# One-hots a step earlier, the sum and the reciprocal of a step behind them, and the transposes last in the step, in the sixteen sorting steps of passes 0 and 1

## The chip, the core and the metric

The kernel runs on one core of one Trainium2 chip. The metric is device time in microseconds (us) of one execution, start to end; lower is better. The program is written by hand for five engines (TensorE, VectorE, ScalarE, GpSimd, SyncE), each with its own stream of instructions in program order, and the streams meet only at semaphores.

## What is computed

`x` is 8 x 32 x 512 (batch, channels, points) and `ctx_4096` gives three coordinates to each of the 8 x 512 points. Each point gets four sort keys (two Morton, two Hilbert), so each batch element has four orders of its 512 points. Two graph layers follow, then a channel mixing, an attention with sigmoid scores and a gated feed-forward part. The graph layers are what this case is about:

```python
inds_sorted = _sorted_indices(coords.transpose(0, 2, 1))      # 4 orders of the points
inds_list = [_window_inds(s) for s in inds_sorted]            # windows of k = 10 along each order
...
neigh = gather(feats, inds)
gf = concatenate([broadcast(center), neigh - center], axis=-1)
...
scores = einsum('bihd,bjhd->bhij', qh, qh) / sqrt(headdim)    # 10 x 10 per point and head
attn = softmax(scores, axis=-1)
out = einsum('bhij,bjhd->bihd', attn, qh).reshape(B * N, k, total)
fused = out @ W_lin.T + b_lin
...
h1 = einsum('oc,bnkc->bonk', W_conv1, g1)
h1 = _lrelu(_instance_norm(h1, (2, 3)))
feats1 = h1.max(axis=-1)                                       # layer 2 runs on feats1
```

## The kernel before

**Passes and steps.** Work on the graph layers goes in four passes (`PASSES`), p = 0 to 3: layer 1 for batch elements 0 to 3 and 4 to 7, then layer 2 for the same halves. A pass has 43 steps (`STEPS`), t = 0 to 42; a step takes G = 12 points, that is 120 rows (12 points x 10 neighbours) of 4 batch elements at once. The steps are a software pipeline over the engines, written out by hand. Every engine runs `pipeline(...)`, which calls its `step(p, t, k)` and then the extra work planned behind that step (`inserts`). `behind(stage, p, t, k)` calls a stage for an earlier step.

**One step on each engine, in program order, before the change** (k = t mod 2 chooses the buffer):

- GpSimd: `form_x` of step t+1 (neighbour minus centre, into `xq`, L638), then `normalise` of step t-1 (`at` = `ex` times `rs`, L656), which waits for the reciprocal.
- TensorE: `scores` of step t (a mask matmul L1102 and 8 matmuls from `xq` L1110), `turn` of step t-2 (4 transposes of `at`, L1123; waits for `normalise`), `products` of step t-3 (L1135; waits for ScalarE's copy `atT`), then inserts.
- ScalarE: `exponentials` of step t (`ex` from `dif`, L853; waits for VectorE's `dif` and for `normalise` of step t-2), `factors` of step t-2 (the copy `atT`, L861), then inserts.
- VectorE: `exp_sum` of t-1 (`sm`, L1483), `score_max` of t (`mx`, L1472), `exp_factor` of t-1 (the reciprocal `rs`, L1490), `output_add` of t-4 (`ys`, L1503), `score_dif` of t (`dif`, L1478), `output_stats` of t-4 (`bst`, L1511), `output_max` of t-4 (`ymax`, L1516), then inserts.
- SyncE: issues the load of a slot of `val` per step, and other loads and stores between them.

**Sorting is done as inserts.** While pass p runs, `prepare(q, j)` for q = p + 1, j = 0 to 32, stands behind steps t = 7 + j. The points are put in order by matmuls with one-hot matrices: VectorE makes, for j = 0 to 15, four one-hots of 128 x 512 f16 (L1371, a comparison of `iota` with a column of `ranks`), into slot n % 8 of `perm`. TensorE uses them in `sort` (8 matmuls, L898) at j + 3, that is behind its step t = 10 + j. Passes 0 and 1 make them (for q = 1 and 2) behind steps 7 to 22; pass 2 loads the matrices that pass 0 had written to DRAM (`perm_out`, 512 KB each, issued by SyncE in pass 0 at t = 9 + j). A one-hot that reuses a slot waits for the sort eight before it, and for `perm_out` of that slot. Other inserts of `prepare` on VectorE: `fT_low` at j = 2 (L1287) and the low part of the sorted features at j = 8, 12, 16, 20 (L1379, a subtraction of two SBUF tensors, 128 x 528). On TensorE: transposes at j = 0 and `centre` matmuls with 512 f32 columns at j = 1 and 2 (in pass 1 also at j = 4 and 5).

**Buffers that tie steps together.** `xq`, `ex`, `at`, `atT`, the score banks and the banks of the transposes are double: `form_x` of step s waits for the scores of s-2, `scores` of s for `dif` of s-2, `exponentials` of s for `normalise` of s-2.

```python
def exp_factor(p, t, k):
    s = STEPS * p + t
    dve.wait_ge(S["sum_done"], s + 1)
    freed(dve, s, "a_ready")
    v.reciprocal(rs[0:ROWS, k, :], sm[0:ROWS, k, :]).then_inc(S["r_ready"], 1)
```

Of the kernel before, what the change touches and what calls it, by code (L numbers as in the profile page):

```python
# [17 lines left out]
B, C, N = 8, 32, 512  # L18
BH = 4
HALVES = B // BH  # L20
M = 4
# [3 lines left out]
NT = N // 128  # L25
# [8 lines left out]
STEPS = -(-N // G)  # L34
# [8 lines left out]
PASSES = [(u, l) for l in range(2) for u in range(HALVES)]  # L43
# [55 lines left out]
def build(nc, d):  # L99
    ctx = ExitStack()  # L100
    with ctx:
        def sb(name, shape, dt):
            return ctx.enter_context(nc.sbuf_tensor(name, shape, dt))

        def sem(name):
            return ctx.enter_context(nc.semaphore(name))
# [18 lines left out]
        iota = sb("iota", [128, N], F16)  # L125
# [26 lines left out]
        ranks = sb("ranks", [128, M * B * NT], F32)  # L152
# [37 lines left out]
        perm = take(2 * M * NT * N, F16).rearrange("p (s m r) -> p s m r", s=8, r=N)  # L190
# [10 lines left out]
        def staging(v):  # L201
            return vst[v if v < UNITS[0] else v % 2]
# [44 lines left out]
        def spread(v, n):  # L247
# [3 lines left out]
        S = {name: sem(name) for name in (  # L251

            "coords x_in consts masks fold_in operands_zeroed key_rows_in weights first_consts points_in chunk_out chunk_in split_out split_in rows_in0 rows_in1 rows_in2 rows_in3 "
            "bind_in ffn_w alpha_ready bound frep0 frep1 stored "

            "scales_ready scales_psum chunks_done chunks_h_done chunk_h_in split_done own_psum own_ready cmp_ready act_counted low_ready dve_counted ranked "

            "folded fold_taken folded_low masked_w zeroed keys_zeroed "

# [23 lines left out]
                eng.wait_ge(S[name], count[0])  # L283
            return link

        def pipeline(eng, p, step, lag, inserts):

            for t in range(STEPS + (lag if p == len(PASSES) - 1 else 0)):
                step(p, t, (p + t) % 2)
                if t < STEPS:  # L290
                    for work in inserts.get(t, ()):
                        work()

        def behind(stage, p, t, k):

            if 0 <= t < STEPS:
                stage(p, t, k)
            elif t < 0 < p:
                stage(p - 1, STEPS + t, k)
# [30 lines left out]
        def spare_work(p, first, prepare, after):  # L330

            plan = {t: list(work) for t, work in first.items()}
            if p + 1 < len(PASSES):
                for j in range(PREP):
                    plan.setdefault(7 + j, []).append(lambda j=j: prepare(p + 1, j))
            else:
                for j in range(AFTER):
                    plan.setdefault(11 + 2 * j, []).append(lambda j=j: after(0, j))  # L340
            return plan
# [536 lines left out]
        def _(pe):  # L878
# [148 lines left out]
            for c in range(3):  # L1027
                ins = nc.tensor.matmul(bank[7][:, 2 * c:2 * c + 2], to_points[:, 128 * c:128 * c + 128], cs[:, 0:5:4],
                                       start=True, stop=True)
# [3 lines left out]
            for l in range(2):  # L1033
# [3 lines left out]
                for m in range(M):  # L1037
                    slot = PERMS[l].index(m)
                    ins = nc.tensor.matmul(bank[0][C * m:C * m + C, 0:O], wlin[l][:, 4 * C + slot:8 * C:4],
                                           wconvT[l][:, 0:O], start=True, stop=True)  # L1040
# [42 lines left out]
            for a in range(2):  # L1083
                ins = nc.tensor.transpose(bank[0][:, 64 * a:64 * a + 64], split_rows[:, a, :], ident[0:64, 0:64])
# [54 lines left out]

            def step(p, t, k):  # L1140
                behind(scores, p, t, k)
                behind(turn, p, t - 2, k)
                behind(products, p, t - 3, 1 - k)

            pe.wait_ge(S["folded_low"], 2)
            for p in range(len(PASSES)):
                pipeline(pe, p, step, 3, spare_work(p, {}, prepare, after))


            pe.wait_ge(S["ffn_w"], 16 * 8)  # L1150
# [20 lines left out]
        def _(dve):  # L1171
            v = nc.vector
# [39 lines left out]
            for x, y, to in ((5, 8, 12), (6, 7, 13), (6, 8, 14)):  # L1212
                ins = v.tensor_tensor(c1(to), c1(x), c1(y), ALU.mult)
# [8 lines left out]
            for c in range(3):  # L1222
                ins = v.tensor_scalar(xyz[:, c, :], xyz[:, c, :], scales[:, 2 * c:2 * c + 1],
                                      scales[:, 2 * c + 1:2 * c + 2], ALU.subtract, ALU.mult)
# [51 lines left out]
            for u in range(HALVES):  # L1276
                link(v.bn_stats(bst[:, u, 0, :], X[:, u, :]))
                ins = v.bn_aggr(mv[:, u, :], bst[:, u, 0, :])
            to_root(ins)
            inverse_root(2)  # L1280
            for u in range(HALVES):
                ins = v.tensor_scalar(FX[:, u, :], X[:, u, :], mv[:, u, 0:1], rstd[:, u:u + 1], ALU.subtract, ALU.mult)
# [3 lines left out]
            def fT_low(q):  # L1286
                v.tensor_tensor(fT[:, 1, :], bank[6][:, :], fT[:, 0, :], ALU.subtract).then_inc(S["fT_lo"], 1)  # L1287
# [7 lines left out]
            for bit in range(BITS - 1, 0, -1):  # L1295
# [12 lines left out]
                if bit in (7, 6):  # L1308
                    l = 7 - bit
# [11 lines left out]
            for w in range(3):  # L1321
                ins = v.tensor_tensor(H[w], H[w], t2, XOR)
# [17 lines left out]
            for j in range(H0, 2 * B):  # L1340
                i, slot, half = j - H0, j % 4, j % 2
                dve.wait_ge(S[f"rows_in{slot}"], 16 * (i // 4) + 16)
                for nt in range(NT):
                    dve.wait_ge(S["low_ready"], NT * i + nt + 1)
                    c, r = NT * j + nt, 2 * B * NT + NT * j + nt
                    ins = v.scalar_tensor_tensor(low_dif[:, 4 * half + nt, :], key_rows[:, slot, 0, :],  # L1346
                                                 own[:, 0, c:c + 1], low_dif[:, 4 * half + nt, :],
                                                 ALU.subtract, ALU.is_lt, accum_out=ranks[:, r:r + 1])
# [5 lines left out]
                .then_inc(S["ranked"], 1)  # L1354
            dve.wait_ge(S["ranked"], 1)

            def prepare(q, j):
                u, l = PASSES[q]
                par = q % 2

                if j < NT * BH and q < 3:

                    b, nt = j // NT, j % NT
                    n = NT * BH * q + j
                    if n >= 8:
                        dve.wait_ge(S["sorted_psum"], n - 7)
                    if NT * BH + 8 <= n < 2 * NT * BH + 8:
                        dve.wait_ge(S[f"perm_out{n % 8}"], 16 * ((n - NT * BH) // 8))
                    for m in range(M):
                        r = (m * B + BH * u + b) * NT + nt  # L1370
                        ins = v.tensor_scalar(perm[:, n % 8, m, :], iota[:, :], ranks[:, r:r + 1], None, ALU.is_equal)  # L1371
                    ins.then_inc(S["onehot"], 1)
                if j == 2 and q:
                    dve.wait_ge(S["fT_hi"], q + 1)
                    fT_low(q)
                for b in range(BH):
                    if j == 8 + NT * b:
                        dve.wait_ge(S["sorted_sb"], 3 * (BH * q + b + 1))
                        v.tensor_tensor(s_hl[:, b, 1, :], Sx[par][:, b, :], s_hl[:, b, 0, :], ALU.subtract)\  # L1379
                            .then_inc(S["sorted_low"], 1)  # L1380
                        if q == 0 and b >= 2:
                            dve.wait_ge(S["sorted_low"], b + 1)
                            for h in range(HEADS):
                                ins = v.tensor_scalar(keys[0][:, b, 1, h, :], s_hl[:, b, 1, :], headmask[:, h:h + 1], None, ALU.mult)
                            if b == BH - 1:
                                ins = v.tensor_scalar(keys[0][:, b, 0, 3, :], s_hl[:, b, 0, :], headmask[:, 3:4], None, ALU.mult)
                            ins.then_inc(S["key_lo"], 1)
                if q == 0 and j == PREP - 1:
                    for i in (3, 4):
                        pos, hs = unit_of(0, i)  # L1390
                        rows = pos.stop - pos.start
                        dve.wait_ge(S["unit_psum"], i + 1)
                        v.tensor_scalar(staging(i)[0:rows, :], bank[FIRST_UNIT_BANK[i]][0:rows, :], 1.0 / W_SCALE, None, ALU.mult)\
                            .then_inc(S["unit_dve"], 1)
# [67 lines left out]
                        ffn_store(0)  # L1462

            for j in range(PREP):
                prepare(0, j)
            def score_columns(k):
                return by_head(bank[k][0:ROWS, 0:BH * COLS])
# [58 lines left out]

            def step(p, t, k):

                behind(exp_sum, p, t - 1, 1 - k)
                behind(score_max, p, t, k)  # L1530
                behind(exp_factor, p, t - 1, 1 - k)
                behind(output_add, p, t - 4, k)
                behind(score_dif, p, t, k)
                behind(output_stats, p, t - 4, k)
                behind(output_max, p, t - 4, k)

            def binding_scales(a):

# [7 lines left out]
            for p in range(len(PASSES)):  # L1546
                first = {3: [lambda p=p: variance(p - 1)], FINISH_AT: [lambda p=p: finish(p - 1)]} if p else {}
                if p == len(PASSES) - 1:
                    for a in range(3):
                        first[6 + a] = [lambda a=a: binding_scales(a)]  # L1550
                pipeline(dve, p, step, 4, spare_work(p, first, prepare, after))
            variance(len(PASSES) - 1)
            finish(len(PASSES) - 1)
            for j in range(AFTER):
# [30 lines left out]
```

## Time and profile before

| | |
|---|---|
| time, median of 3 runs | 689.97 us (685.54 to 692.06) |
| the profiled execution | 691.33 us, of which its span is 689.5 us |
| busy in the span | PE 522.4 us (76%), DVE 598.7 (87%), ACT 336.5 (49%), POOL 385.3 (56%) |
| first step of pass 0 to first step of pass 1, by their `mx` | 134.77 to 261.41 us |
| one-hots of L1371 in passes 0 and 1 | 32 groups of 4, from 151.0 to 340.5 us |
| granted TensorE clock, mean | 0.839 |

In the profile PE is TensorE's matmuls, DVE is VectorE, ACT is ScalarE, POOL is GpSimd. Times in rows of a timeline count from the start of the span. A busy share is no limit by itself: what ends last in each stretch must be read from the waits. The granted clock is 1.00 at 2.4 GHz and 0.50 at 1.2 GHz; a mean between them says how the stretch is divided.

### The profile page before, as it was taken

Reading aid. Unit: us, or ns where it says so; the run is one execution under the profiler, and the core shown is the slowest. Engines: PE = TensorE matmul, PEld = TensorE weight load, DVE = VectorE, ACT = ScalarE, POOL = GpSimd, SP = SyncE. Lnnn points to the kernel's source line nnn. Section 1 sums busy time; section 2 is a strip of 40 time slices with the busy share of each in tenths; the row PEclk is TensorE's granted clock in tenths of the full one; section 3 lists DMA queues with packets and bytes.
Section 4 is the critical chain, followed back from the end, with each engine's and each line's share of the span. In section 5 each row is a group of like instructions: output and inputs, shape, how many; then the busy total and the mean of one; then the engine's idle time right before and its main releaser. Section 6 shows DMA issues by size and latency. Waiting matters only on the chain.

```text
span 689.5 us, 15689 instructions
## 1 busy us (share of the span) xinstructions
PE 522.4 (76%) x5088; PEld 327.4 (47%) x5088; DVE 598.7 (87%) x1893; ACT 336.5 (49%) x729; POOL 385.3 (56%) x458
## 2 busy tenths in 40 slices
PE   2777756487857877786787779887975989888877
PEld 2523321254434654433455455455753656665655
DVE  7885899689999889999997898998899799989752
ACT  7469976543554534433355454454444253444242
POOL 9131790274446668444476766665675999655100
PEclk9989997876689979788699889999896755977879
DMA  3102612315432530110026374714514411110000
GB/s 77 22 1 45 170 44 62 90 48 177 155 159 77 97 65 20 45 41 14 11 40 142 103 239 138 233 38 96 144 47 152 129 45 29 33 29 27 11 1 30
DMA packets 45352, 53.94 MB, mean 78 GB/s; under 512 B 8032, under 2 KB 34984, under 8 KB 45248
## 3 DMA queue, kind: packets, MB, share of 16 engines
q1 hardware_dynamic: 36108, 46.68, 24.5%
q10 hardware_dynamic: 8320, 6.19, 3.0%
q8 instruction: 40, 0.66, 0.4%
q0 software_dynamic: 848, 0.11, 0.2%
q14 instruction: 36, 0.29, 0.1%
HBM read 29.74 MB, written 15.56 MB: 66 GB/s over the span
## 4 chain that ended last, share of the span: by engine, by line
DVE 39%; issue 19%; POOL 15%; PE 11%; DMA 8%; ACT 4%; SPq 3%; DVEq 0%; POOLq 0%; ACTq 0%
DVE arena L1371 7%; DMA value_scratch<-cen 6%; POOL xq L638 6%; POOL at L656 6%; DVE dif L1478 4%; DVE sm L1483 4%; DVE arena L1346 4%; DVE rs L1490 3%; DVE bst L1511 3%; DVE ys L1503 2%; PE bank L965 2%; DVE ymax L1516 2%; PE bank L1123 2%; SPq L397 2%; PE bank L1135 1%
## 5 line engine op out<-in xcount | busy, mean ns | idle before, releaser
L656 POOL TENSOR_TENSOR at<-ex,rs 120x336 f32<-120x336 f32 x172 | 130.5, 759 | 183.1 <-DVE rs L1490 181.8
L853 ACT ACTIVATE ex<-dif 120x336 f32<-120x336 f32 x172 | 83.1, 483 | 268.8 <-DVE dif L1478 263.9
L638 POOL TENSOR_TENSOR xq<-arena 128x480 f16<-128x480 f32 x172 | 178.0, 1035 | 26.5 <-ACT arena L729 20.3
L1123 PE MATMUL bank<-ident,at 120*84 120x120 f32 x688 | 124.5, 313 | 61.3 <-POOL at L656 60.1
L1135 PE MATMUL bank<-atT,val 84*32 84x120 f32 (+1 forms) x1376 | 106.4, 318 | 21.9 <-ACT atT L861 14.5
L1123 PEld LDWEIGHTS bank<-ident,at 120*84 120x84 f32 x688 | 76.7, 140 | 78.3 <-POOL at L656 75.8
L1110 PE MATMUL bank<-arena,xq 128*128 128x84 f16 x1376 | 99.2, 225 | 11.1 <-DMA arena<-arena 5.6
L1483 DVE TENSOR_REDUCE sm<-ex 120x16 f32<-120x336 f32 x172 | 85.1, 495 | 23.6 <-ACT ex L853 23.4
L1472 DVE TENSOR_REDUCE mx<-bank 120x16 f32<-120x336 f32 x172 | 85.6, 497 | 20.2 <-PE bank L1110 20.1
L1110 PEld LDWEIGHTS bank<-arena,xq 128*128 128x128 f16 x1376 | 87.8, 111 | 29.5 <-POOL xq L638 7.1
L861 ACT COPY atT<-bank 84x480 f32<-84x480 f32 x172 | 92.3, 537 | 1.5 <-PE bank L1123 1.5
L1135 PEld LDWEIGHTS bank<-atT,val 84*32 84x32 f32 (+1 forms) x1376 | 57.3, 139 | 66.2 <-ACT atT L861 49.2
L1478 DVE TENSOR_TENSOR dif<-bank,mx 120x336 f32<-120x336 f32 x172 | 84.6, 492 | 0.0
L1371 DVE TENSOR_SCALAR arena<-iota,ranks 128x512 f16<-128x512 f16 x192 | 78.4, 472 | 0.2 <-DVE ranks L1353 0.2
L1511 DVE BATCH_NORM_STATS2 bst<-ys 128x6 f32<-128x120 f32 (+1 forms) x258 | 62.7, 270 | 0.1
L1102 PE MATMUL bank<-inner_mask,rows_ind 128*128 128x336 bf16 x168 | 61.9, 368 | 0.3 <-DVE dif L1478 0.3
L898 PE MATMUL bank<-arena,fT 128*32 128x512 f16 x512 | 47.2, 449 | 16.8 <-DVE arena L1371 13.7
L1061 PE MATMUL bank<-arena 128*128 (+1 forms) x192 | 47.8, 397 | 15.6 <-ACT bank L830 11.1
L830 ACT ACTIVATE bank<-bank 128x512 f32<-128x512 f32 x96 | 55.5, 578 | 8.1 <-PE bank L1061 8.1
L1516 DVE TENSOR_REDUCE ymax<-ys 128x12 f32<-128x120 f32 (+1 forms) x172 | 55.1, 320 | 0.0
L613 POOL TENSOR_SCALAR arena<-arena,own 128x512 f32<-128x512 f32 x32 | 33.1, 1051 | 28.1 <-DMA arena<-split_scratch 28.1
L1503 DVE TENSOR_TENSOR ys<-bank,z 128x120 f32<-128x120 f32 (+1 forms) x172 | 48.5, 282 | 0.4 <-PE bank L1135 0.4
(199 smaller groups left out, 658.7 us busy)
## 6 DMA issues: line engine op xcount, KB each, us to landing
perm_scratch<-arena SPq DMA_DIRECT2D x16, 512.0 KB, 3.3
arena<-perm_scratch SPq DMA_DIRECT2D x16, 512.0 KB, 5.3
val<-value_scratch SPq DMA_DIRECT2D x86, 84.0 KB
arena<-split_scratch SPq DMA_DIRECT2D x8, 512.0 KB, 5.4
val<-value_scratch SPq DMA_DIRECT2D x86, 42.0 KB
arena<-arena SPq DMA_DIRECT2D x48, 66.0 KB
value_scratch<-fT ACTq DMA_DIRECT2D x11, 256.0 KB, 5.2
value_scratch<-cen ACTq DMA_DIRECT2D x11, 256.0 KB, 4.6
```

What stands on the lines that cost most here:

```text
L638: ins = g.tensor_tensor(out, src, cen, ALU.subtract)
L656: g.tensor_tensor(by_head(at[0:ROWS, k, :]), by_head(ex[0:ROWS, k, :]), spread(heads(rs[0:ROWS, k, :]), SPAN), ALU.mult).then_inc(S["a_rea ...
L853: nc.scalar.activation(ex[0:ROWS, k, :], dif[0:ROWS, k, :], ACT.Exp, scale=HEAD_SCALE)\
L861: nc.scalar.copy(atT[:, k, :], bank[2 + k][0:COLS, 0:BH * ROWS]).then_inc(S["aT_sb"], 1)
L1110: ins = nc.tensor.matmul(sc[:, COLS * b:COLS * b + COLS], xq[:, k, ROWS * b:ROWS * b + 128], keys[par][:, b, a, :, G * t:G * t + SPAN], st ...
L1123: ins = nc.tensor.transpose(bank[2 + k][0:COLS, ROWS * b:ROWS * b + ROWS], at[0:ROWS, k, COLS * b:COLS * b + COLS], ident[0:ROWS, 0:ROWS])
L1135: ins = nc.tensor.matmul(bank[Y_BANK[k]][r:r + O, c:c + ROWS], val[:, s % SLOTS, O * b:O * b + O], atT[:, k, ROWS * b:ROWS * b + ROWS], st ...
L1371: ins = v.tensor_scalar(perm[:, n % 8, m, :], iota[:, :], ranks[:, r:r + 1], None, ALU.is_equal)
L1472: v.tensor_reduce(heads(mx[0:ROWS, k, :]), score_columns(k), AX.X, ALU.max).then_inc(S["mx_done"], 1)
L1478: v.tensor_tensor(by_head(dif[0:ROWS, k, :]), score_columns(k), spread(heads(mx[0:ROWS, k, :]), SPAN), ALU.subtract).then_inc(S["d_ready"], 1)
L1483: v.tensor_reduce(heads(sm[0:ROWS, k, :]), by_head(ex[0:ROWS, k, :]), AX.X, ALU.add).then_inc(S["sum_done"], 1)
L1511: v.bn_stats(bst[:, g, bass.ds(t, 1), :], ys[:, k, ROWS * g:ROWS * g + real])
```

## The change

In the steps t = 6 to 21 of passes 0 and 1 (`sorting(p, t)`):

- VectorE: `exp_sum` of t-1 goes from the head of the step to behind `output_max`; `exp_factor` of t-1 (the reciprocal) goes behind all inserts of the step (`close`). The one-hots stand in the plan one step earlier (6 + j for 7 + j) and behind the rest of `prepare` of that step.
- TensorE: `turn` of t-2 goes from between `scores` and `products` to behind the inserts (`close`).

GpSimd, ScalarE and SyncE keep their programs. In all other steps the order of each engine is the same, except that step 22 has no one-hots and step 6 has. No instruction is added or removed.

```diff
--- before.py
+++ after.py
@@ -283,13 +283,19 @@
                 eng.wait_ge(S[name], count[0])
             return link
 
-        def pipeline(eng, p, step, lag, inserts):
+        def pipeline(eng, p, step, lag, inserts, close=None):
 
             for t in range(STEPS + (lag if p == len(PASSES) - 1 else 0)):
                 step(p, t, (p + t) % 2)
                 if t < STEPS:
                     for work in inserts.get(t, ()):
                         work()
+                if close and t < STEPS and sorting(p, t):
+                    close(p, t, (p + t) % 2)
+
+        def sorting(p, t):
+
+            return p < 2 and 6 <= t < 6 + NT * BH
 
         def behind(stage, p, t, k):
 
@@ -1139,12 +1145,16 @@
 
             def step(p, t, k):
                 behind(scores, p, t, k)
+                if t >= STEPS or not sorting(p, t):
+                    behind(turn, p, t - 2, k)
+                behind(products, p, t - 3, 1 - k)
+
+            def close(p, t, k):
                 behind(turn, p, t - 2, k)
-                behind(products, p, t - 3, 1 - k)
 
             pe.wait_ge(S["folded_low"], 2)
             for p in range(len(PASSES)):
-                pipeline(pe, p, step, 3, spare_work(p, {}, prepare, after))
+                pipeline(pe, p, step, 3, spare_work(p, {}, prepare, after), close)
 
 
             pe.wait_ge(S["ffn_w"], 16 * 8)
@@ -1354,22 +1364,22 @@
                 .then_inc(S["ranked"], 1)
             dve.wait_ge(S["ranked"], 1)
 
+            def one_hots(q, j):
+                u, l = PASSES[q]
+                b, nt = j // NT, j % NT
+                n = NT * BH * q + j
+                if n >= 8:
+                    dve.wait_ge(S["sorted_psum"], n - 7)
+                if NT * BH + 8 <= n < 2 * NT * BH + 8:
+                    dve.wait_ge(S[f"perm_out{n % 8}"], 16 * ((n - NT * BH) // 8))
+                for m in range(M):
+                    r = (m * B + BH * u + b) * NT + nt
+                    ins = v.tensor_scalar(perm[:, n % 8, m, :], iota[:, :], ranks[:, r:r + 1], None, ALU.is_equal)
+                ins.then_inc(S["onehot"], 1)
+
             def prepare(q, j):
                 u, l = PASSES[q]
                 par = q % 2
-
-                if j < NT * BH and q < 3:
-
-                    b, nt = j // NT, j % NT
-                    n = NT * BH * q + j
-                    if n >= 8:
-                        dve.wait_ge(S["sorted_psum"], n - 7)
-                    if NT * BH + 8 <= n < 2 * NT * BH + 8:
-                        dve.wait_ge(S[f"perm_out{n % 8}"], 16 * ((n - NT * BH) // 8))
-                    for m in range(M):
-                        r = (m * B + BH * u + b) * NT + nt
-                        ins = v.tensor_scalar(perm[:, n % 8, m, :], iota[:, :], ranks[:, r:r + 1], None, ALU.is_equal)
-                    ins.then_inc(S["onehot"], 1)
                 if j == 2 and q:
                     dve.wait_ge(S["fT_hi"], q + 1)
                     fT_low(q)
@@ -1462,6 +1472,8 @@
                         ffn_store(0)
 
             for j in range(PREP):
+                if j < NT * BH:
+                    one_hots(0, j)
                 prepare(0, j)
             def score_columns(k):
                 return by_head(bank[k][0:ROWS, 0:BH * COLS])
@@ -1526,13 +1538,22 @@
 
             def step(p, t, k):
 
-                behind(exp_sum, p, t - 1, 1 - k)
+                late = t < STEPS and sorting(p, t)
+                if not late:
+                    behind(exp_sum, p, t - 1, 1 - k)
                 behind(score_max, p, t, k)
-                behind(exp_factor, p, t - 1, 1 - k)
+                if not late:
+                    behind(exp_factor, p, t - 1, 1 - k)
                 behind(output_add, p, t - 4, k)
                 behind(score_dif, p, t, k)
                 behind(output_stats, p, t - 4, k)
                 behind(output_max, p, t - 4, k)
+                if late:
+                    behind(exp_sum, p, t - 1, 1 - k)
+
+            def close(p, t, k):
+
+                behind(exp_factor, p, t - 1, 1 - k)
 
             def binding_scales(a):
 
@@ -1548,7 +1569,11 @@
                 if p == len(PASSES) - 1:
                     for a in range(3):
                         first[6 + a] = [lambda a=a: binding_scales(a)]
-                pipeline(dve, p, step, 4, spare_work(p, first, prepare, after))
+                plan = spare_work(p, first, prepare, after)
+                if p + 1 < 3:
+                    for j in range(NT * BH):
+                        plan.setdefault(6 + j, []).append(lambda j=j: one_hots(p + 1, j))
+                pipeline(dve, p, step, 4, plan, close)
             variance(len(PASSES) - 1)
             finish(len(PASSES) - 1)
             for j in range(AFTER):
```

## Rows read from the trace of the kernel before

**Rows 1.** Busy time by engine in four stretches (us busy, instructions; clock; DMA share; GB/s)

```profile
149.20:210.90 61.70, 45.83 (x470) 25.41 (x468) 61.70 (x180) 28.96 (x54) 28.45 (x33) 0.75 0.43 158
279.10:340.70 61.60, 45.16 (x468) 24.32 (x470) 61.60 (x179) 21.68 (x47) 28.47 (x33) 0.80 0.11 30
210.90:240.00 29.10, 21.56 (x299) 14.76 (x297) 25.55 (x81) 14.23 (x31) 19.12 (x22) 0.95 0.36 79
...
291.28:302.51 11.23, 10.86 (x99) 5.03 (x91) 11.23 (x35) 3.37 (x7) 5.22 (x6) 0.70 0.18 47
```

**Rows 2.** Timeline of one sorting step, DVE and POOL (start, duration, engine, line, operation)

```profile
203.75 0.49 DVE L1472 TENSOR_REDUCE mx<-bank 120x16 f32<-120x336 f32 x1
204.17 0.23 DVE L1490 RECIPROCAL rs<-sm 120x16 f32<-120x16 f32 x1
204.33 0.21 DVE L1503 TENSOR_TENSOR ys<-bank,z 128x120 f32<-128x120 f32 x1
204.46 0.48 DVE L1478 TENSOR_TENSOR dif<-bank,mx 120x336 f32<-120x336 f32 x1
204.48 0.75 POOL L656 TENSOR_TENSOR at<-ex,rs 120x336 f32<-120x336 f32 x1 [2.00 <-DVE rs L1490]
...
205.07 0.25 DVE L1516 TENSOR_REDUCE ymax<-ys 128x12 f32<-128x120 f32 x1
205.19 1.02 POOL L638 TENSOR_TENSOR xq<-arena 128x480 f16<-128x480 f32 x1
205.24 1.91 DVE L1371 TENSOR_SCALAR arena<-iota,ranks 128x512 f16<-128x512 f16 x4
...
207.08 0.49 DVE L1483 TENSOR_REDUCE sm<-ex 120x16 f32<-120x336 f32 x1
...
207.49 0.49 DVE L1472 TENSOR_REDUCE mx<-bank 120x16 f32<-120x336 f32 x1
```

**Rows 3.** The chain that ended last, 150 to 215 us (start, us, what)

```profile
155.08 0.76 issue
...
183.48 0.62 DVE arena L1379
```

**Rows 4.** One-hots ahead of the passes: ns min/median/max

```profile
L1371 DVE TENSOR_SCALAR arena<-iota,ranks x64: 334/340/392, 105.3 to 123.1; 128x512 f16<-128x512 f16 x64
```

**Rows 5.** One-hots in passes 0 and 1, as one group (busy us, mean ns)

```profile
L1371 DVE TENSOR_SCALAR arena<-iota,ranks 128x512 f16<-128x512 f16 x128 | 61.3, 538 | 0.0
```

**Rows 6.** Timeline of one ordinary step, without one-hots

```profile
148.09 0.50 DVE L1478 TENSOR_TENSOR dif<-bank,mx 120x336 f32<-120x336 f32 x1
...
148.82 1.03 POOL L638 TENSOR_TENSOR xq<-arena 128x480 f16<-128x480 f32 x1
...
149.13 0.50 DVE L1483 TENSOR_REDUCE sm<-ex 120x16 f32<-120x336 f32 x1 [0.18 <-ACT ex L853]
...
150.26 0.49 DVE L1478 TENSOR_TENSOR dif<-bank,mx 120x336 f32<-120x336 f32 x1
```

**Rows 7.** Timeline of pass 0, step 23: POOL, DVE's L1379 and PE

```profile
212.67 1.03 POOL L638 TENSOR_TENSOR xq<-arena 128x480 f16<-128x480 f32 x1
212.72 1.54 DVE L1379 TENSOR_TENSOR arena<-arena 128x528 f16<-128x528 f32 x1
...
212.77 0.61 PE L1123 MATMUL bank<-ident,at 120*84 120x120 f32 x4 [1.43 <-POOL at L656]
...
214.38 0.51 PE L1110 MATMUL bank<-arena,xq 128*128 128x84 f16 x8
```

**Rows 8.** Timeline of PE alone in a sorting step at the lower clock

```profile
166.64 1.03 PE L1123 MATMUL bank<-ident,at 120*84 120x120 f32 x4 [0.35 <-POOL at L656]
...
169.01 0.46 PE L1102 MATMUL bank<-inner_mask,rows_ind 128*128 128x336 bf16 x1
169.27 0.76 PE L1110 MATMUL bank<-arena,xq 128*128 128x84 f16 x8
170.38 1.02 PE L1123 MATMUL bank<-ident,at 120*84 120x120 f32 x4 [0.35 <-POOL at L656]
```

## The prediction, made before the changed kernel was run

> **What bounds the kernel now.** I read the busy times by stretch first. In both stretches with one-hots VectorE is busy for the whole of it (61.70 of 61.70 us, 61.60 of 61.60), while TensorE has 45.8 and 45.2 and GpSimd half; in the ordinary stretch after them it is 25.55 of 29.10 [rows 1]. So in the sixteen sorting steps of a pass nothing but VectorE's own stream sets the pace, and a wait moved elsewhere can't help unless that stream gets shorter. Next the timeline of one such step, to see what the stream consists of. From one `mx` to the next, 203.75 to 207.49, is 3.74 us [rows 2]. By differences of start times: `mx` 0.42, `rs` 0.16, `ys` 0.13, `dif` to `ymax` 0.61, `ymax` 0.17, the four one-hots 1.84, `sm` 0.41; their sum is 3.74. Then the chain that ended last: it has a piece of 0.76 us called "issue" in such a step, a time that no instruction on record explains [rows 3]. The durations of the one-hots explain it. Ahead of the passes, with GpSimd not at `xq`, 64 of them take 0.340 us in the middle and at most 0.392 [rows 4]. In the passes the mean of 128 is 0.538 [rows 5]. That is 4 x (0.538 - 0.340) = 0.79 us too much for each group of four. The timeline tells where it sits: `xq` on GpSimd starts at 205.19 and the one-hots at 205.24, so they start together, every time, since both follow the reciprocal: `rs` at 204.17 frees `at` at 204.48, `xq` follows, and VectorE gets to the one-hots 1.07 us after `rs` [rows 2].
>
> VectorE is busy on paper through these 0.79 us; the busy share hides the stall.
>
> **The change, part by part.** *The reciprocal behind the one-hots.* Take the start of `rs` as 0 and keep all durations of [rows 2]. VectorE does next `mx` (0.16), `ys` (0.58), `dif` (0.71), `ymax` (1.32), `sm` (1.49), and the next one-hots at 1.90. GpSimd starts `at` at 0.31 and `xq` at 0.31 + 0.71 = 1.02, done at 2.04. The overlap falls from 0.97 us (205.24 to 206.21) to 0.14. What an overlap costs: 0.97 costs 0.79 now, so about 0.18 of it is free, and 0.14 should cost nothing; the bounds are 0 and 0.14. I take 0.02. The step becomes 3.74 - 0.79 + 0.02 = 2.97. Over 32 groups: 25.3 us less the 0.6, so 24.7.
>
> The Trainium skill, "SBUF — State Buffer", section "SBUF: two separate sides", says that VectorE in a two-port mode and GpSimd share one pair of ports under an exclusive lock, held for the whole instruction, the other side blocked until it ends. By that rule a one-hot would pay its full 0.14 of overlap, 4.5 us over the 32. The rows speak for something a little milder (0.79 paid of 0.97).
>
> *`sm` behind `ymax`.* The same instruction at another place. It now runs beside `xq`; in ordinary steps it does so already (`xq` 148.82 to 149.85, `sm` at 149.13) and takes 0.50 against 0.49 [rows 2, 6]. Its operand `ex` is a step old by then, so no wait. `dif` comes after `mx` and `ys`, 0.55 after `mx`'s start with 0.49 of `mx`: 0.06 is left for the semaphore. I take 0, at most 0.05 a step.
>
> *L1379* now stands ahead of the one-hots in two steps a pass. It costs 0.62 clean [rows 3] and 1.54 beside a whole `xq` [rows 7]; it starts at 1.90 with `xq` ending at 2.04, so it pays nothing, at most 0.14 x 4. In steps 23 and 27 nothing about it changes.
>
> *What waits for the late reciprocal.* `at` of t-1 comes at 1.06 into the next step. Behind it on GpSimd is `xq` of t+2 (2.04), needed for scores of t+2. On TensorE `turn` starts at 1.12; then mask and scores: at the full clock 0.61 and about 0.7, so the scores are there at 2.7 [rows 7]; `mx` of t+2 is due at 2.97 + 0.16 = 3.13. Slack 0.4. ScalarE's exponentials need `at` at 1.06 and `dif` at 1.2: no new wait. ScalarE's `atT` copy then lies beside the scores, and products have slack of a step.
>
> *Transposes last.* At the full clock TensorE needs 2.12 us from `turn` to the end of the scores (212.77 to 214.89) [rows 7], well below 2.97. At the lower clock it needs 3.39 (166.64 to 170.03), and today 0.35 of waiting hides it [rows 8]. With 2.97 it is no longer hidden: up to 0.42 a step. Today the granted clock is 0.75 and 0.80 in the two stretches, half clock for 50% and 40% of them, some 15 of the 32 steps; the ordinary stretch is at 0.95 [rows 1]. With TensorE idle for 29% of a step in place of 43% I expect ten such steps: 10 x 0.42 = 4.2 (bounds 0 and 13.4). The f32 matmuls of `centre` come on top: around steps 10 to 12 of pass 1 TensorE is busy 10.86 of 11.23 us at a clock of 0.70 [rows 1], and three steps will offer 8.9. Part of that is half clock, counted already; 1.0 more.
>
> *Into and out of the sixteen.* Going in costs nothing: step 6 gets a group of one-hots with GpSimd idle. Going out, step 22 is ordinary, but `turn` of step 20 starts only 1.12 into it and the scores of 23 end 2.12 after that, 3.24; `mx` of 23 would be due at 0.57 + 2.17 = 2.74 (an ordinary step is 2.17, 148.09 to 150.26 [rows 6]). 0.5 a pass, up to 1.7 at the lower clock. I take 0.6 each, 1.2.
>
> *SyncE's queue* keeps its order; `perm_out` waits for one-hots that come sooner.
>
> **Sum.** 24.7 - 4.2 - 1.0 - 1.2 = 18.3 us. The profiled execution was 691.3 us, so 673.0. It lies 1.3 us above the median of the runs; against that median of 690.0 it gives 671.7. I say 671.5.
>
> **Rivals.** *B, TensorE stays at its full clock.* The half-clock terms go (4.2 and 1.0): a gain of 23.5, 666.5 us. For it: less idle time, and 0.95 where the steps are short. Against: the clock falls even there. The Trainium skill, "TensorE: Matmul & The Clock Gate", Part 1, says that activity releases the throttle, which points this way; pass 0 and pass 1 agree only in part, since in 291.28 to 302.51 TensorE is 97% busy at 0.70.
>
> *C, TensorE becomes the bound.* Half clock in all 32 steps: 13.4 + 1.0 + two exits of 1.7: gain 24.7 - 17.8 = 7; in some 22 of them, 9.2 + 1.5 + 2.4, gain 11.6. I price it at 678.
>
> *D, the overlap stays in part,* by the lock as the page has it or because `xq` drifts later by 0.1 to 0.3: 0.14 to 0.4 a step, 4 to 13 us off the gain, 675 to 682; I price it at 676.
>
> *E, the change doesn't do what it says.* VectorE's stream is pulled into waiting for scores (chain reciprocal, `at`, `xq`, scores, `mx`), so that the step stays at about 3.7 and 0.79 turns from a stretched one-hot into idle time: 690. It would need 0.6 us more between `rs` and the `mx` two steps on than the 2.7 us worked out.
>
> *F, slower: loads of `val` come late in pass 0.* There 512 KB of `perm_out` and a load go out per step, 158 GB/s at a DMA share of 0.43 [rows 1]; at 2.97 us a step the same bytes make 199 GB/s and 0.54. If they needed over 4.5 us a step, the sixteen steps of pass 0 would lose 1.5 each, 24 us, which eats the gain of both passes; beyond that it is slower, 693. A share of 0.54 speaks against.
>
> **Chances.** The forecast 0.57, B 0.12, C 0.13, D 0.10, E 0.05, F 0.03. The forecast's own range is 668 to 676. The whole range takes in B's 666.5 with 2 us below it (664.5) for the spread of the runs, and C and D to 679.5; E, F and the tail of C stay out. 1% is 6.9 us, about what a measurement of this kernel can tell from no change: faster 0.91 (all but E, F and a little of C), same 0.06, slower 0.03.
>
> **What the changed profile would show.** One-hots of passes 0 and 1 with a mean near 0.345 and none near 1.1; from `mx` to `mx` about 2.95 in a sorting step at the full clock and about 3.4 at the lower, with VectorE idle before `mx` in the latter; no 0.76 of "issue" in the chain; `rs` behind the one-hots and `xq` ending just as the next group starts; step 22 at about 2.8; passes 2 and 3 unchanged. I am wrong if VectorE waits before `mx` at the full clock as well, if one-hots over 0.5 remain, or if steps outside the sixteen have grown.

## The result, and the profile after

| | before | changed |
|---|---|---|
| time, median | 689.96 us (685.54 to 692.06, 4 runs) | 668.43 us (666.07 to 670.23, 4 runs) |
| the profiled execution, its span | 691.33, 689.5 | 667.88, 666.1 |
| ratio to before, 95% interval | | 0.9694, 0.9656 to 0.9731 |
| mean granted clock | 0.839 | 0.877 |

The kernel became 21.5 us faster by the medians; 671.5 was forecast, a gain of 18.5, and the range of 664.5 to 679.5 holds the result. One execution of those below (671.2 us, in the second run of "transposes last in step 22 too") was in a slower state of the chip, and is left out of that run's median and ratio.

The one-hots first, since the prediction hung on them: their group in passes 0 and 1 (busy us, mean ns of one), and their least, middle and longest duration.

```profile
L1377 DVE TENSOR_SCALAR arena<-iota,ranks 128x512 f16<-128x512 f16 x128 | 36.2, 346 | 0.0
```

```profile
L1377 DVE TENSOR_SCALAR arena<-iota,ranks x128: 333/346/357, 147.5 to 313.8; 128x512 f16<-128x512 f16 x128
```

The mean was 538 ns [rows 5] and is 346; not one of the 128 is longer than 357 ns. 128 x 0.192 = 24.6 us less on VectorE. One sorting step at the full clock, VectorE and GpSimd and TensorE's transposes, from reciprocal to reciprocal:

```profile
188.83 0.24 DVE L1502 RECIPROCAL rs<-sm 120x16 f32<-120x16 f32 x1
188.99 0.44 DVE L1484 TENSOR_REDUCE mx<-bank 120x16 f32<-120x336 f32 x1
189.14 0.75 POOL L662 TENSOR_TENSOR at<-ex,rs 120x336 f32<-120x336 f32 x1 [1.86 <-DVE rs L1502]
189.35 0.26 DVE L1515 TENSOR_TENSOR ys<-bank,z 128x120 f32<-128x120 f32 x1
189.53 0.49 DVE L1490 TENSOR_TENSOR dif<-bank,mx 120x336 f32<-120x336 f32 x1
189.85 1.03 POOL L644 TENSOR_TENSOR xq<-arena 128x480 f16<-128x480 f32 x1
...
189.95 0.61 PE L1129 MATMUL bank<-ident,at 120*84 120x120 f32 x4 [1.27 <-POOL at L662]
...
190.14 0.26 DVE L1528 TENSOR_REDUCE ymax<-ys 128x12 f32<-128x120 f32 x1
190.31 0.49 DVE L1495 TENSOR_REDUCE sm<-ex 120x16 f32<-120x336 f32 x1
...
190.72 1.13 DVE L1377 TENSOR_SCALAR arena<-iota,ranks 128x512 f16<-128x512 f16 x4
...
191.77 0.24 DVE L1502 RECIPROCAL rs<-sm 120x16 f32<-120x16 f32 x1
191.94 0.44 DVE L1484 TENSOR_REDUCE mx<-bank 120x16 f32<-120x336 f32 x1
192.09 0.75 POOL L662 TENSOR_TENSOR at<-ex,rs 120x336 f32<-120x336 f32 x1 [1.21 <-DVE rs L1502]
```

`xq` runs from 189.85 to 190.88 and the one-hots start at 190.72, 0.16 us before it ends; they take 1.13 us where they took 1.91 [rows 2]. From `mx` to `mx` is 2.95 us, 0.79 less than the 3.74 of before.

The same from above: the stretches of steps 6 to 21 in passes 0 and 1 (columns as in rows 1).

```profile
145.71:195.25 49.54, 34.32 (x440) 20.05 (x440) 49.54 (x181) 29.46 (x52) 27.29 (x33) 0.97 0.51 186
264.56:314.62 50.06, 39.73 (x444) 23.14 (x444) 49.81 (x181) 22.48 (x44) 26.29 (x31) 0.86 0.14 36
```

VectorE is still busy all the time in the first stretch and but for 0.25 us in the second: it was the bound and is still the bound. Its share says 100% before and after, with a fifth of each step gone (0.79 of 3.74 us). The granted clock is 0.97 and 0.86, against 0.75 and 0.80 over the like stretches [rows 1]. The chain that ended last now runs through GpSimd in these steps: `at`, `xq`, then 1.17 us named "issue". That piece is GpSimd's wait for the late reciprocal, 1.21 in brackets at 192.09; the 0.76 us of [rows 3] are gone, but the name "issue" is not.

One place got worse. Step 22, the first behind the sixteen, here in pass 0, TensorE with GpSimd's `xq` and VectorE's `mx` of step 23:

```profile
195.75 1.03 POOL L644 TENSOR_TENSOR xq<-arena 128x480 f16<-128x480 f32 x1
...
195.85 0.73 PE L1129 MATMUL bank<-ident,at 120*84 120x120 f32 x4 [1.48 <-POOL at L662]
...
196.51 0.62 PE L1141 MATMUL bank<-atT,val 84*32 84x120 f32 x8
...
196.91 1.08 PE L904 MATMUL bank<-arena,fT 128*32 128x512 f16 x8
...
198.18 0.76 PE L1116 MATMUL bank<-arena,xq 128*128 128x84 f16 x8
...
198.98 0.51 DVE L1484 TENSOR_REDUCE mx<-bank 120x16 f32<-120x336 f32 x1 [1.49 <-PE bank L1116]
```

TensorE stands idle for 1.48 us until the last late `at`, with products and sort, which could run, queued behind the transposes. Then all of it runs in series, most of it at the lower clock (0.63 granted from 195.25 to 198.98), and VectorE waits 1.49 us. `mx` to `mx` is 3.73 us in this step and 3.68 in step 22 of pass 1; an ordinary step is 2.17.

The account over steps 5 to 22 of both passes, by the starts of `mx`: 66.04 + 67.70 us before, 54.76 + 57.14 after, 21.8 less. One-hots 24.6, the two exits (step 22 of each pass, over the ordinary 2.17) back 1.56 + 1.51, and 0.5 back in pass 1 where steps of 3.19, 3.02 and 3.13 stand for 2.95. `sm` moving behind `mx` takes 0.70 and 0.45 off step 5 and puts 0.36 on step 21 each: 0.4 gained. That makes 21.4. The other 1.6 of the 23.4 us between the two spans lie outside these steps, where the same code runs; what made them is open.

Steps 17 and 18 of pass 1 are at the lower clock throughout, and only the second is longer than 2.95:

```profile
298.66:301.61 2.95, 2.51 (x25) 1.63 (x21) 2.95 (x13) 1.04 (x2) 1.74 (x2) 0.50 0.05 15
301.61:304.74 3.13, 3.13 (x33) 1.94 (x31) 3.02 (x13) 1.33 (x3) 1.77 (x3) 0.50 0.05 14
```

### The profile page after: what moved, and what is told of

The parts are those of the page before. It is cut to its first block, busy times and chain, and to the rows that moved or that the text cites. A ratio compares the mean times of both kernels' runs of the same rounds, so it can differ in the third digit from the quotient of the medians.

```text
span 666.1 us, 15689 instructions
## 1 busy us (share of the span) xinstructions
PE 502.2 (75%) x5088; PEld 317.8 (48%) x5088; DVE 573.4 (86%) x1893; ACT 339.1 (51%) x729; POOL 384.8 (58%) x458
## 4 chain that ended last, share of the span: by engine, by line
POOL 25%; DVE 24%; issue 20%; PE 14%; DMA 8%; SPq 4%; ACT 3%; POOLq 0%; DVEq 0%; ACTq 0%
POOL xq L644 12%; POOL at L662 11%; DVE arena L1356 4%; DMA value_scratch<-cen 3%; DVE dif L1490 3%; PE bank L1129 2%; PE bank L1141 2%; DVE arena L1377 2%; DVE sm L1495 2%; PE bank L971 2%; PE bank L1116 2%; DVE rs L1502 2%; SPq L403 2%; DMA value_scratch<-fT 2%; DVE bst L1523 1%
## 5 line engine op out<-in xcount | busy, mean ns | idle before, releaser
L1129 PE MATMUL bank<-ident,at 120*84 120x120 f32 x688 | 119.2, 303 | 52.2 <-POOL at L662 51.2
L1141 PE MATMUL bank<-atT,val 84*32 84x120 f32 (+1 forms) x1376 | 104.0, 311 | 23.6 <-ACT atT L867 13.4
L1129 PEld LDWEIGHTS bank<-ident,at 120*84 120x84 f32 x688 | 74.1, 136 | 79.5 <-POOL at L662 73.8
L1116 PE MATMUL bank<-arena,xq 128*128 128x84 f16 x1376 | 96.2, 221 | 18.1 <-POOL xq L644 11.7
L1116 PEld LDWEIGHTS bank<-arena,xq 128*128 128x128 f16 x1376 | 83.3, 109 | 39.7 <-POOL xq L644 21.6
L1108 PE MATMUL bank<-inner_mask,rows_ind 128*128 128x336 bf16 x168 | 60.0, 357 | 0.3 <-DVE dif L1490 0.3
L1377 DVE TENSOR_SCALAR arena<-iota,ranks 128x512 f16<-128x512 f16 x192 | 53.3, 346 | 0.2 <-DVE ranks L1363 0.2
L904 PE MATMUL bank<-arena,fT 128*32 128x512 f16 x512 | 43.2, 415 | 13.1 <-DVE arena L1377 12.9
L1515 DVE TENSOR_TENSOR ys<-bank,z 128x120 f32<-128x120 f32 (+1 forms) x172 | 50.2, 292 | 0.8 <-PE bank L1141 0.8
```

The lines of the kernel that those rows point to most:

```text
L1116: ins = nc.tensor.matmul(sc[:, COLS * b:COLS * b + COLS], xq[:, k, ROWS * b:ROWS * b + 128], keys[par][:, b, a, :, G * t:G * t + SPAN], st ...
L1129: ins = nc.tensor.transpose(bank[2 + k][0:COLS, ROWS * b:ROWS * b + ROWS], at[0:ROWS, k, COLS * b:COLS * b + COLS], ident[0:ROWS, 0:ROWS])
L1141: ins = nc.tensor.matmul(bank[Y_BANK[k]][r:r + O, c:c + ROWS], val[:, s % SLOTS, O * b:O * b + O], atT[:, k, ROWS * b:ROWS * b + ROWS], st ...
```

## Experiments

Each ratio is to the kernel before on the same chip, with its 95% interval.

| kernel | median us | before us | ratio |
|---|---|---|---|
| VectorE's part alone | 676.13 | 690.46 | 0.9788 (0.9739 to 0.9838) |
| TensorE's part alone | 690.31 | 690.46 | 0.9991 (0.9955 to 1.0027) |
| one-hots early, no more | 687.57 | 690.46 | 0.9963 (0.9932 to 0.9993) |
| before, `xq` waits | 661.75 | 690.46 | 0.9594 (0.9546 to 0.9642) |
| the changed kernel | 668.90 | 692.74 | 0.9659 (0.9620 to 0.9698) |
| changed, transposes last in step 22 too | 664.61 | 692.74 | 0.9596 (0.9557 to 0.9635) |
| changed, sum behind the one-hots | 684.03 | 692.74 | 0.9877 (0.9839 to 0.9915) |
| `xq` waits, wider | 663.02 | 692.74 | 0.9565 (0.9524 to 0.9606) |
| before, `xq` waits, again | 663.64 | 691.54 | 0.9585 (0.9548 to 0.9622) |
| `xq` waits, wider, again | 661.54 | 691.54 | 0.9570 (0.9540 to 0.9599) |
| transposes last in step 22 too, again | 665.73 | 691.54 | 0.9616 (0.9581 to 0.9650) |

**TensorE's part alone.**

```diff
 def step(p, t, k):                     # TensorE; VectorE as before
     behind(scores, p, t, k)
-    behind(turn, p, t - 2, k)
+    if t >= STEPS or not sorting(p, t):
+        behind(turn, p, t - 2, k)      # in sorting steps behind the inserts
     behind(products, p, t - 3, 1 - k)
```

> TensorE's part alone: transposes last, VectorE as before. Theory: VectorE's stream is the bound and is untouched, one-hots keep a mean of 0.538: 687 to 692 us. Rival (transposes carry the gain): 680 or less.

690.31 us, ratio 0.9991: nothing. The one-hots keep their mean:

```profile
L1381 DVE TENSOR_SCALAR arena<-iota,ranks 128x512 f16<-128x512 f16 x128 | 61.3, 537 | 0.0
```

**One-hots early, no more.** Against the changed kernel: the sum, the reciprocal and the transposes go back to where they were before; only the one-hots stay a step earlier and behind the rest of `prepare`. (TensorE's lines are put back too; they are not shown.)

```diff
-    late = t < STEPS and sorting(p, t)
+    late = False
...
-    pipeline(dve, p, step, 4, plan, close)
+    pipeline(dve, p, step, 4, plan)
```

> One-hots a step earlier and behind the rest of prepare; sum and reciprocal at the head and transposes in the middle, as before. Theory: xq and one-hots still start together, mean 0.538, in steps 15 and 19 it is L1379 that now starts beside xq and the one-hots behind it are clean: 685 to 691 us. Rival (being early matters): 680 or less.

687.57 us. In its profile a sorting step is still 3.74 us. The mean is 0.503 and not 0.538 since in three steps a pass another insert (`fT_low`, L1379) now meets `xq` in the one-hots' place. `fT_low` takes 0.67 beside a whole `xq`, as it does elsewhere, and the one-hots behind it meet only the rest of `xq`; that step is 3.74 and was 4.34. In steps 15 and 19 it is L1379 that meets `xq` and takes 1.54, so they are 4.42 and were 4.36. About 0.5 a pass (0.6 less twice 0.06) is all that being early brings in the sorting steps. The interval of the ratio, 0.9932 to 0.9993, ends just under 1, so a gain of 0.5 to 4.7 us is possible, far from the change's 21.

**VectorE's part alone.** The changed kernel with TensorE's `turn` back between scores and products.

```diff
     behind(scores, p, t, k)
-    if t >= STEPS or not sorting(p, t):
-        behind(turn, p, t - 2, k)
+    behind(turn, p, t - 2, k)
     behind(products, p, t - 3, 1 - k)
```

> VectorE's part of the change alone; TensorE keeps the transposes between scores and products. Theory (the gain is the one-hots no longer started together with xq on GpSimd): the one-hots have a mean near 0.346 us, a sorting step is 2.95 to 3.2 us, since the transposes now wait for the late reciprocal with products, sort and the next scores queued behind them: 672 to 680 us. Rival (the transposes moved last carry the gain): 684 or more.

676.13 us; the one-hots' mean is 0.344. Two thirds of the gain are there without any change on TensorE. Most sorting steps take 2.99 to 3.02 us, but 4.47 in step 7 of both passes, and 4.09, 3.99 and more in pass 1. Step 11 of pass 1 shows why, with TensorE and `mx`:

```profile
285.13 0.61 PE L1129 MATMUL bank<-ident,at 120*84 120x120 f32 x4 [0.96 <-POOL at L662]
...
285.67 0.41 PE L1141 MATMUL bank<-atT,val 84*32 84x120 f32 x8
...
286.01 1.13 PE L913 MATMUL bank<-cen,wcen 128*128 128x512 f32 x2
...
287.06 0.61 PE L904 MATMUL bank<-arena,fT 128*32 128x512 f16 x8
...
287.77 0.48 PE L1116 MATMUL bank<-arena,xq 128*128 128x84 f16 x8
...
288.29 0.51 DVE L1480 TENSOR_REDUCE mx<-bank 120x16 f32<-120x336 f32 x1 [0.99 <-PE bank L1116]
```

TensorE is idle for 0.96 us before the transposes, and the next scores come behind all that was queued after them. In the changed kernel this work is done while `at` is being made. So the transposes last give nothing by themselves; they keep the late reciprocal from costing some 7 us (676.13 against 668.90, not in one comparison; by the ratios 0.9 to 1.3% of 690).

**The kernel before, with `xq` made to wait.** The most direct test of the cause: VectorE, TensorE, ScalarE and SyncE as before, one wait added on GpSimd.

```diff
 def form_x(p, t, k):
     ...
+    if p < 2 and 9 <= t < 9 + NT * BH:
+        pool.wait_ge(S["onehot"], NT * BH * (p + 1) + t - 8)
```

> The kernel before with one edit on GpSimd: xq of step t+2 waits until the one-hots of step t are done. All orders are those of before, the reciprocal stays early. Theory (overlap in time on GpSimd and VectorE is the whole cost): one-hots near 0.345, sorting steps 2.95, less 0.92 in each of four steps where L1379 now meets the delayed xq: 690 - 25.3 + 3.7 = 668, 666 to 671. Rival (the late reciprocal or the order as such gives the gain): 686 or more.

661.75 us, and 663.64 in the second run: 5 to 7 us under the changed kernel. The two were never in one comparison; the ratios to before are 0.9594 and 0.9585, against 0.9694 and 0.9659. The one-hots have a mean of 0.350. A sorting step, where `at` comes early and `xq` after the one-hots:

```profile
179.26 0.51 DVE L1474 TENSOR_REDUCE mx<-bank 120x16 f32<-120x336 f32 x1
...
180.07 0.76 POOL L658 TENSOR_TENSOR at<-ex,rs 120x336 f32<-120x336 f32 x1
...
180.75 1.14 DVE L1373 TENSOR_SCALAR arena<-iota,ranks 128x512 f16<-128x512 f16 x4
...
181.80 0.51 DVE L1485 TENSOR_REDUCE sm<-ex 120x16 f32<-120x336 f32 x1
182.04 1.03 POOL L640 TENSOR_TENSOR xq<-arena 128x480 f16<-128x480 f32 x1 [1.21 <-DVE arena L1373]
182.21 0.51 DVE L1474 TENSOR_REDUCE mx<-bank 120x16 f32<-120x336 f32 x1
```

`mx` to `mx` is 2.95, as in the changed kernel, with the order of before. So taking the overlap away is enough, and the late reciprocal and the late transposes add nothing to it. This kernel has no exit to pay: step 22 has one-hots and takes 2.95, step 23 takes 2.52 (3.37 before), since there L1379 starts 0.03 us ahead of `xq` and takes 0.71. My expectation had L1379 pay in steps 15 and 19, where it follows the one-hots. It doesn't. It starts 0.24 us ahead of the freed `xq` and takes 0.71; it is `xq` that takes 1.36:

```profile
175.28 0.71 DVE L1381 TENSOR_TENSOR arena<-arena 128x528 f16<-128x528 f32 x1
175.52 1.36 POOL L640 TENSOR_TENSOR xq<-arena 128x480 f16<-128x480 f32 x1 [1.21 <-DVE arena L1373]
```

The steps are 3.57, 0.62 over the others, which is L1379 at its clean length. The 3.7 us not paid there and the 1.7 us gained in the two steps 23 (0.85 each) are 5.4 of the 6.3 us by which the result lies under the 668 expected (666 to 671).

**The sum behind the one-hots too,** which lets the one-hots start 0.41 us earlier, deeper in `xq`.

```diff
     behind(output_max, p, t - 4, k)
-    if late:
-        behind(exp_sum, p, t - 1, 1 - k)
...
 def close(p, t, k):
+    behind(exp_sum, p, t - 1, 1 - k)
     behind(exp_factor, p, t - 1, 1 - k)
```

> The changed kernel with the sum behind the one-hots as well, so that the one-hots start 0.41 us earlier, 0.55 us before xq ends (0.16 in the changed kernel). Theory (of an overlap the first 0.18 us are free, the rest is paid): 0.37 a step, first one-hot near 0.7 us, 12 us more than the changed kernel, 678 to 682. By a lock paid in full it would be 0.55 - 0.16 more than the changed kernel's own, about the same size, and the changed kernel's first one-hots would be stretched by 0.16, which they are not. Rival (only a common start matters): 668.

684.03 us, 15.1 more than the changed kernel in the same comparison; 10 to 14 was expected. The step is 3.45. Its one-hots as a group, and one step's `xq`, one-hots, sum and reciprocal:

```profile
L1377 DVE TENSOR_SCALAR arena<-iota,ranks 128x512 f16<-128x512 f16 x128 | 45.0, 412 | 0.0
```

```profile
182.59 1.03 POOL L644 TENSOR_TENSOR xq<-arena 128x480 f16<-128x480 f32 x1
...
183.04 1.51 DVE L1377 TENSOR_SCALAR arena<-iota,ranks 128x512 f16<-128x512 f16 x4
184.47 0.49 DVE L1495 TENSOR_REDUCE sm<-ex 120x16 f32<-120x336 f32 x1
185.00 0.25 DVE L1502 RECIPROCAL rs<-sm 120x16 f32<-120x16 f32 x1
```

Most first one-hots of a group take 0.725 us where `xq` ends 0.575 after their start: 0.38 more than clean, the 0.37 expected. The missing 0.12 a step is between `sm` and `rs`: with nothing between them the reciprocal starts 0.53 after the sum, where another operation behind the sum starts at 0.41. I read that as the wait for the sum's result. 0.38 + 0.12 = 0.50, the whole difference to 2.95.

One step of this profile, step 8 of pass 1, takes 4.29. Its granted clock is 0.52, and TensorE's `centre` matmuls stand before the scores that VectorE waits for:

```profile
280.28 2.08 PE L913 MATMUL bank<-cen,wcen 128*128 128x512 f32 x2 [0.41 <-ACT cen L772]
...
284.03 0.51 DVE L1484 TENSOR_REDUCE mx<-bank 120x16 f32<-120x336 f32 x1 [0.76 <-PE bank L1116]
```

**Transposes last in step 22 too.** The changed kernel, TensorE's range one step longer.

```diff
+def turn_last(p, t):
+    return p < 2 and 6 <= t < 7 + NT * BH     # TensorE; VectorE keeps sorting(p, t)
```

> The changed kernel, with TensorE's transposes last in step 22 too. In the changed kernel VectorE waits 1.4 to 1.5 us before mx of step 23 in both passes. Theory: in step 22 the transposes wait for the last late reciprocal with products and sort queued behind them; behind the sort they cost nothing: wait gone, 2 to 3 us less than the changed kernel. Rival (the wait is xq's, GpSimd being behind by one at): no difference.

> The changed kernel with TensorE's transposes last in step 22 too, again: still 3 to 5 us less than the changed kernel's 0.966 to 0.969 of before, so a ratio of 0.958 to 0.964, and 1 to 4 us more than pool_waits_2 at most.

664.61 against 668.90 in one comparison, 4.3 less where 2 to 3 were expected, and a ratio of 0.9616 in the other, within the 0.958 to 0.964 expected. Step 22 falls to 2.16 and 2.17, and step 23 from 3.39 and 3.38 to 2.69 and 2.68. In step 22 and at the end of 23 in pass 0:

```profile
196.41 0.61 PE L1135 MATMUL bank<-ident,at 120*84 120x120 f32 x4 [0.70 <-POOL at L668]
...
197.40 0.51 PE L1122 MATMUL bank<-arena,xq 128*128 128x84 f16 x8 [0.23 <-POOL xq L650]
...
197.97 0.50 DVE L1491 TENSOR_REDUCE mx<-bank 120x16 f32<-120x336 f32 x1
...
198.99 0.76 POOL L668 TENSOR_TENSOR at<-ex,rs 120x336 f32<-120x336 f32 x1
199.46 0.86 DVE L1396 TENSOR_TENSOR arena<-arena 128x528 f16<-128x528 f32 x1
...
199.71 1.50 POOL L650 TENSOR_TENSOR xq<-arena 128x480 f16<-128x480 f32 x1
```

The scores now follow the transposes directly and `mx` of step 23 has no wait. The second gain was not foreseen. With VectorE ahead of GpSimd, L1379 (here L1396) starts 0.25 us before `xq` and takes 0.86 in place of 1.54 [rows 7], while `xq` takes 1.50 in place of 1.03. The 0.16 that L1379 takes over its clean 0.70 fits `at`, which runs on GpSimd until 199.75: L1379 ends 0.57 after it, as it ends 0.56 after `xq` in [rows 7].

**`xq` waits, wider.** The kernel "one-hots early, no more" with this on GpSimd: a wait for the one-hots, and one also where L1379 stands alone.

```diff
+    if p < 2 and 8 <= t < 8 + NT * BH:
+        pool.wait_ge(S["onehot"], NT * BH * (p + 1) + t - 7)
+    elif p < 3 and t in (17, 21, 25, 29):
+        pool.wait_ge(S["sorted_low"], BH * (p + 1) + (t - 17) // 4 + 1)
```

> Orders of before but the one-hots a step earlier and behind prepare; xq waits for the one-hots beside it and, in steps without them, for L1379 (steps 23 and 27 of passes 0 and 1; 15, 19, 23 and 27 of pass 2). Theory: the 25.3 us of the one-hots, no entry or exit cost, and 0.85 for each of eight L1379: 690 - 32 = 658, 655 to 663. Rival (a delayed xq makes the scores late in ordinary steps): L1379's part gives nothing, 664 to 666.

> The wider version again. In its profile the eight steps with L1379 alone fell from 3.37 to 2.52 (four) and from 3.37 to 2.95 (four), 5.1 us in all. Theory (they are on VectorE's path and nothing gives them back): 3 to 5 us less than pool_waits_2. Rival (given back at waits later in the same pass): within 1.5 us of it.

> The kernel before with xq waiting for the one-hots, again, beside the wider version on the same chip: a ratio to the kernel before of 0.956 to 0.963.

L1379 is clean in all ten places from 195 to 480 us, in the changed kernel most are not; ns least, middle and longest, the changed kernel first:

```profile
L1389 DVE TENSOR_TENSOR arena<-arena x10: 702/1122/1554, 200.5 to 444.9; 128x528 f16<-128x528 f32 x10
```

```profile
L1389 DVE TENSOR_TENSOR arena<-arena x10: 698/702/728, 200.5 to 436.7; 128x528 f16<-128x528 f32 x10
```

The medians are 663.02 and 661.54, the narrower version's 661.75 and 663.64: ratios 0.9565 and 0.9570 against 0.9594 and 0.9585. Both are faster than the kernel before and the changed kernel. The wider version's first run, 663.02, lies just outside the 655 to 663 expected, and 5 us over its 658. In their common comparison the wider version is 2.1 us faster, between the 3 to 5 us of the theory and the 1.5 us of the rival, and the intervals overlap: neither is settled.

> The changed kernel once more, to stand beside the three that vary it: 666 to 670 us.

668.90 us, ratio 0.9659.

## Why the prediction was right, and where it was wrong

- **VectorE as the bound, with 0.79 us a group of stall counted as busy time:** right. TensorE's part alone gives 0.9991, the overlap taken away with no reordering gives 0.9594 and 0.9585.
- **24.7 us from the one-hots:** measured 24.6, and this is the step on which the forecast stood. That an overlap of 0.14 us costs nothing was right too: 0.16 cost nothing in the changed kernel, 0.575 cost 0.38, and the 0.97 of before cost 0.79. In each case the first one-hot ends 0.14 to 0.20 us after `xq`. A wait for the whole of it, as the Trainium skill, "SBUF — State Buffer", section "SBUF: two separate sides", has it, would have stretched the first one-hots of the changed kernel; the measurement decides, and about 0.2 us at the head are free. Rival D is out. (Its price was also added up wrongly: 13 us off the gain would give 684.5 and not 682, beyond the stated range.)
- **The sum and `dif` at their new places:** right; `sm` takes 0.49 beside `xq`, and `dif` starts 0.54 after `mx` in the step shown. L1379 ahead of the one-hots takes 0.70 to 0.73 in steps 15 and 19, so it pays next to nothing, as forecast.
- **TensorE at half clock, 4.2 us, and `centre`, 1.0:** this step failed in size. The forecast took ten steps at 0.42 us and 1.0 us more for `centre`; the excess over 2.95 in steps 6 to 20 is some 0.5 us in all. Two reasons show in the profile. Few sorting steps were at the lower clock (0.97 and 0.86 over the two stretches). And such a step needn't pay: step 17 of pass 1 is at 0.50 throughout and takes 2.95, step 18 at 0.50 takes 3.13. I had priced every one at TensorE's 3.39, as if TensorE had nothing in hand; at the full clock it idles for 1.27 us before a step's transposes (the 1.27 in brackets at 189.95), which can be used up first by the steps that follow. That part is argued, no run measured it. A third reason is luck: in the profiled execution the `centre` matmuls of step 8 fell at the full clock and take 1.13. Where they fall at the lower clock, the term is there. In the kernel with the sum behind the one-hots they take 2.08 in that step, and it takes 0.84 more than its neighbours. Rival B, the full clock, is what came nearest (666.5, against 668.43 measured). Why the clock was higher is open, since other executions of the same code differ in it too.
- **The exits, 1.2 us:** 3.1 measured. The mechanism (scores of step 23 behind a late `turn`, products and sort) was the right one, and 1.7 us each was the price given for the lower clock. Both exits of the profiled execution were at the lower clock for most of the step (granted 0.63 and 0.64) and cost 1.56 and 1.51; the forecast had taken 0.6 us each. In another profile of the same kernel, pass 0 leaves at the full clock and step 22 takes 2.63: the 0.5 of the working. The kernel with transposes last in step 22 confirms the place: 2.16.
- **Why transposes last are needed:** the working gave each queue its order but never asked what VectorE's part would cost alone. It is 7 us.
- **E and F:** no wait at the full clock before `mx` in the sixteen, no late load of `val`, though the DMA share rose to 0.51 from 0.43 (0.54 worked out). E's condition was worked out too small: with the slack of 0.4, losing the 0.79 would take some 1.2 us more in the path, not 0.6.
- **Left out of the sum:** `sm` moving behind `mx` gained 0.4 us, and the 1.6 us outside the sorting steps have no term.

So the mechanism and the main term were right. That the total came within 3 us owes something to luck: two terms were off with opposite sign, 4.7 too much at half clock and 1.9 too little at the exits.

## What to carry to other kernels

When VectorE is busy for 100% of a stretch, look at the longest and the middle duration of each of its operations before believing it: an operation three times its own length beside one GpSimd operation is a wait in disguise. Taking the two apart in time pays, and it may take only one wait on the engine that has time to spare; here it did better than reordering the programs of two engines, which needs its own repair where the range ends. With that repair (0.9596 and 0.9616) the reordering comes close to the one wait (0.9594 and 0.9585); between these two the intervals overlap. A result made later must be matched on every queue that has other work behind its consumer, for one step longer than the producer's range.

## What the runs showed of the hardware

- GpSimd's `xq` (two f32 operands, 1.03 us) and VectorE's f16 one-hot (0.34 us) don't run together: where `xq` is already running, the one-hot ends some 0.15 us after it, up to 1.13 us in all, and an overlap of 0.16 us costs nothing. The time is on record as busy time of the one-hot and as "issue" in the chain, not as a wait.
- It goes both ways. L1379, a subtraction of two SBUF tensors, takes 0.71 when it starts 0.24 us ahead of `xq`, and `xq` then takes 1.36 in place of 1.03; starting 0.05 us behind `xq` it takes 1.54 [rows 7]. This agrees with the Trainium skill, "SBUF — State Buffer", section "Who interferes with whom", where issue order decides who blocks and an operation with two SBUF inputs contends with a GpSimd instruction that reads SBUF. Reductions (`sm`, 0.49) weren't touched, nor was `fT_low`, with one of its two operands in PSUM (0.67).
- A VectorE operation directly behind the one whose result it waits for starts 0.12 us later than behind one it doesn't (`sm` to `rs`, 0.53, against 0.41 from `sm` to another operation).
